# A DRAIN of GpSimd behind two of the 32 experts' scatters

## The diff under test

After the scatters of experts 13 and 26, on both branches of the flag, GpSimd executes one DRAIN. Nothing else is changed.

```diff
@@ -1270,6 +1270,8 @@
                         scatter(e, 1, P, 16, True)
                     with eng.Else():
                         scatter(e, 0, 64, 32, True)
+                    if e in (13, 26):
+                        eng.drain()
 
             @block.tensor
             def _(eng):
```

## The computation

```python
x = x + _L0_attn_ref(_layernorm(x), Wq, Wk, Wv, Wo)            # x is 1 x 2048 x 512
x = x + _L0_ffn_ref(_layernorm(x), w_cls, bias, w_gate_up, w_down)

# _moe_forward: E = 32 experts, 32 zero experts, K = 8, CAP = 256, SCALE = 1.5
scores = jax.nn.softmax(logits, axis=-1)
_, topk_idx = jax.lax.top_k(scores + bias[None, :], K)
w = w / (w.sum(-1, keepdims=True) + EPS) * SCALE
gu = jnp.einsum('ech,ehf->ecf', buf, w_gate_up)                 # buf: tokens gathered by expert
g, u = jnp.split(gu, 2, axis=-1)
act = jax.nn.silu(g) * u
y = jnp.einsum('eci,eih->ech', act, w_down)
out = routed_out * (1.0 + w_z.sum(-1, keepdims=True))
```

## The kernel as it stood

| what | value |
|---|---|
| time, median of 3 runs | 958.33 us (957.64 to 958.46) |
| profiled execution: time | 956.62 us |
| profiled execution: span | 954.7 us |
| PE busy | 909.0 us (95%), 4432 instructions |
| DVE busy | 772.3 us (81%) |
| ACT busy | 503.3 us (53%) |
| POOL (GpSimd) busy | 475.7 us (50%), 395 instructions |
| gathers, L1240, in the experts stage | 64, mean 1187 ns, 75.9 us |
| scatters, L1250 | 39, mean 1684 ns, 65.7 us |
| idle of POOL before the scatters | 40.9 us, of which 29.4 us until an earlier scatter landed |

### Profiler output for the unedited kernel

The page is one execution under the profiler, slowest core; times in us unless marked ns, Lnnn a source line. Parts: engine busy times, 40 slices in busy tenths (PEclk is TensorE's granted clock), DMA queues, the critical chain, the costliest instruction groups (busy, mean ns, idle before and its releaser), DMA issues. The chain is left out here.

```text
span 954.7 us, 14619 instructions
## 1 busy us (share of the span) xinstructions
PE 909.0 (95%) x4432; PEld 737.1 (77%) x4432; DVE 772.3 (81%) x1843; ACT 503.3 (53%) x867; POOL 475.7 (50%) x395
## 2 busy tenths in 40 slices
PE   5899999999999999999999999999998999999995
PEld 3677888888888888888877888888875767767784
DVE  6988888888888888888987777777766789888882
ACT  5455555556545554465556222333223588787782
POOL 1466766667666676666650000000002767676852
PEclk9999999999999999999999999999999999999998
DMA  9011111111111111111185477443217889899942
GB/s 316 7 34 50 39 53 59 45 50 42 59 50 46 49 54 47 50 45 40 58 307 171 143 275 260 162 136 131 94 47 275 233 267 336 253 297 317 327 61 40
DMA packets 67367, 127.05 MB, mean 133 GB/s; under 512 B 12072, under 2 KB 14504, under 8 KB 65232
## 3 DMA queue, kind: packets, MB, share of 16 engines
q1 hardware_dynamic: 58144, 114.67, 34.4%
q0 software_dynamic: 9136, 11.31, 6.6%
HBM read 106.53 MB, written 32.90 MB: 146 GB/s over the span
## 5 line engine op out<-in xcount | busy, mean ns | idle before, releaser
L615 POOL TENSOR_TENSOR a_t<-a_t 128x512 f32<-128x512 f32 x80 | 105.0, 1313 | 98.7 <-DVE a_t L378 98.7
L624 POOL TENSOR_TENSOR a_fQ<-a_fQ,a_den 128x512 f32<-128x512 f32 x64 | 88.0, 1374 | 71.8 <-DVE a_den L416 71.8
L213 PE MATMUL a_PQ<-w_h,a_xT_h 128*128 128x512 f32 x384 | 108.0, 404 | 7.7 <-DVE w_l L365 7.7
L1093 POOL TENSOR_SCALAR r_vr<-r_mv 128x1 f32<-128x1 f32 x16 | 8.4, 524 | 195.8 <-DVE r_mv L918 195.8
L802 PE MATMUL r_PY<-w_h,r_o_h 128*128 128x512 f32 x256 | 105.0, 410 | 0.0
L213 PE MATMUL a_PQ<-w_l,a_xT_h 128*128 128x512 f32 x384 | 104.3, 394 | 0.0
L213 PE MATMUL a_PQ<-w_h,a_xT_l 128*128 128x512 f32 x384 | 103.6, 392 | 0.0
L802 PE MATMUL r_PY<-w_h,r_o_l 128*128 128x512 f32 x256 | 100.5, 393 | 0.0
L412 DVE CUSTOM_DVE_ANT_0 a_m<-a_fQ,a_z 128x128 f32<-128x128 f32 x256 | 100.3, 444 | 0.0
L1240 POOL DMA_INDIRECT m_xg<-xn2d,si x64 | 75.9, 1187 | 48.7 <-DVE m_xg L1377 17.5
L802 PE MATMUL r_PY<-w_l,r_o_h 128*128 128x512 f32 x256 | 99.8, 390 | 0.0
(11 more groups left out here) (190 smaller groups left out, 2266.4 us busy)
## 6 DMA issues: line engine op xcount, KB each, us to landing
oT<-a_o SPq DMA_DIRECT2D x64, 256.0 KB, 2.4
v_l<-in_wgu SPq DMA_DIRECT2D x32, 512.0 KB, 6.3
raw<-in_wgu SPq DMA_DIRECT2D x24, 512.0 KB, 5.8
v_l<-oT SPq DMA_DIRECT2D x11, 1024.0 KB, 7.3
v_l<-in_wd SPq DMA_DIRECT2D x16, 512.0 KB, 6.9
raw<-in_wd SPq DMA_DIRECT2D x12, 512.0 KB, 5.8
v_h<-oT SPq DMA_DIRECT2D x5, 1024.0 KB, 6.7
out<-r_x SPq DMA_DIRECT2D x18, 256.0 KB, 2.0
```

The source lines that it names most:

```text
L213: last = eng.matmul(bank[:, :], a[:, k, :], w[:, 4 * i + k, :], start=s == 0 and k == 0, stop=s == 2 and k == 3)
L615: eng.tensor_tensor(t1[:, r % 2, :], t1[:, r % 2, :], t2[:, r % 2, :], ALU.add).then_inc(sm["xr"], 1)
L624: eng.tensor_tensor(q, q, den[:, n % 2, :].unsqueeze(2).broadcast_to([P, 4, P]), ALU.mult).then_inc(sm["fs"], 1)
```

## Forecast, written ahead of the run

TensorE was taken to set the pace in the experts stage, with the last scatter ending its chain; the added DRAINs summed to 0 to 0.3 us, a gain behind that scatter being possible. Forecast 958.1 us, range 956.0 to 959.9.

## On the chip

The edit hardly moved the run time (-0.32%).

| | before | after |
|---|---|---|
| time, median of 5 runs | 958.32 us (957.64 to 958.46) | 955.2 us (954.49 to 955.77) |
| span of the profiled execution | 954.7 us | 953.3 us |
| closing DRAIN of GpSimd | 7.87 us | 4.03 us |
| end of the last scatter to end of span | 6.5 us | 2.6 us |

The ratio is 0.9968 with a 95% interval of 0.9953 to 0.9983: the kernel is 3.1 us faster.

A forecast was written before the change was run, and what follows sets the result against it.

The forecast's parts named there:

- nothing of the change lies on the path that sets the end: End of the experts stage: last chain is TensorE m_PY, ScalarE m_y, last scatter ending at 948.23; sum 0 to 0.3 us.
- The gain that it allowed as a possibility: Behind the last scatter: closing DRAIN cut by at most 2 to 3 us, giving 956 us; faster by over 0.2%, chance 0.2.
- The length of the halts: Each added DRAIN on GpSimd: a few tenths of a us, or 2.49 to 4.26 us if it waits for the scatter's landing.
- behind expert 26 the DRAIN would be hidden by the next scatter's wait: Behind expert 26: no gathers left, next scatter must wait for the landing anyway, so the DRAIN there is hidden.
- GpSimd's lag does not reach the end: Experts stage: delayed gathers are for an expert about eight ahead, GpSimd has idle time, lag gone after a few experts.
- The way to slower: Experts stage: scatters 4 us late delay weight loads, TensorE waits some 3 us, 961 us; slower by over 0.2%, chance 0.16.

## Review

### Why the prediction was wrong

**What made the kernel faster.** The program could not end before GpSimd's closing DRAIN did, and an earlier DRAIN of GpSimd takes over a part of its work. Before, the closing DRAIN found 103 indirect DMAs issued since GpSimd's last DRAIN and ended 4.60 us behind the last packet of GpSimd's DMA queue, with every engine idle. With DRAINs behind experts 13 and 26 it finds 6 and ends 0.64 us behind it: 3.96 us less at the very end, and the time fell by 3.1 us (interval 1.6 to 4.5). The two added DRAINs found 61 and 36 indirect DMAs and ended 2.86 and 1.86 us behind the last packet; TensorE worked for most of that time (2.54 of 2.80 us and 1.32 of 1.90 us). The time followed the end of the closing DRAIN: with one DRAIN alone, behind expert 13, 20 or 26, it ended 2.11, 1.21 and 0.61 us behind the last packet, and the kernel was faster by 1.75, 3.05 and 4.01 us by the medians. Nothing was gained ahead of it: from the first gather to the end of the last scatter it took 214.4 us before and 215.8 after. A DRAIN put directly ahead of the closing one took 7.91 us, left 47 ns to the closing one and changed the time by nothing (ratio 1.0, 0.999 to 1.0009), and waits for landed scatters in place of the two DRAINs changed nothing either (ratio 1.0004, 0.9995 to 1.0013).

**The step that failed: that nothing of the change lies on the path that sets the end.** The prediction took the end of the chain of waits, the last scatter at 948.23 us, as the end of the path, and summed to 0 to 0.3 us. The span ran on to 954.7, and the path ran with it, through the closing DRAIN. The chain's last piece was already the block's end in GpSimd's queue (`POOLq L1208`, cut off at 948.23 us); the view of that line shows a DRAIN of 7872 ns there.

**The gain that it allowed as a possibility was real, and under-sized.** It said that if the closing DRAIN grows with the transfers since the last one, at most 2 to 3 us would go, and gave faster a chance of 0.2. The condition held. The size was off because the landing of the last scatter was put at 2.5 to 4.3 us, from GpSimd's idle times between scatters; those contain the wait for the next `y`. The scatters at 933.60 and 939.27 us, ahead of which it read 2.49 and 4.26 us, came 0.8 us behind the end of ScalarE's `y` (932.77 and 938.45), while the last packet ahead of the second had moved by 936.85. The landing of the last scatter itself took 1.64 us, and 4.60 of the 6.5 us were DRAIN. So the closing DRAIN lost 3.96 us where at most 2 to 3 were allowed.

**The length of the halts was under-sized.** It said some tenths of a us, or 2.49 to 4.26 us if the DRAIN waits for the landing. Behind expert 13 GpSimd was idle for 8.55 us: 4.9 us until its last packet, then 2.86 us of DRAIN, and the way to the next instruction. The DRAIN waits for the landing, in a stretch in which the DMA engines are full (share 1.02 from 851.5 to 856.4 us), and adds its own part on top.

**That behind expert 26 the DRAIN would be hidden by the next scatter's wait was right in outcome only.** GpSimd was idle for 4.86 us there. The last packet had moved at 932.65 us and the `y` of expert 27 had been there since 929.56, but the DRAIN ran on to 934.51, and the next scatter began at 935.71. So the DRAIN did hold this scatter back, and the five behind it made that good: the last one began 0.8 us behind the end of its own `y`, at 949.25 us.

**That GpSimd's lag does not reach the end held for experts 20 and 26, within the noise, and not quite for expert 13.** With a DRAIN behind expert 20 or 26 alone the time fell by about what the closing DRAIN lost (3.05 us for 3.39, and 4.01 for 3.99), the second with a halt of 9.2 us. With one behind expert 13 alone the closing DRAIN lost 2.49 us and the time fell by at most 2.1 by its interval, so some tenths of a us or more were paid inside the stage. Where is not shown: from 870 to 890 us TensorE was busy for 18.31 and 18.34 us in the two kernels with a DRAIN behind expert 13, for 18.75 us with one behind expert 31, but also for only 18.48 us with one behind expert 26, which comes later than that stretch.

**The way to slower, late loads of weights that cost TensorE 3 us, did not come at these places.** SyncE's waits for scatters ahead of its loads did grow, from 62.1 us in all and 7.3 at the longest to 74.4 and 11.2, but no idle time of TensorE from 740 us on ended with a load of weights. The kernel can get slower by another way: with one DRAIN behind expert 29 the last scatter ended at 956.55 us and the time was 959.49 us (ratio 1.0013, 1.0002 to 1.0023), since in the 6.6 us behind the last packet TensorE had only 1.79 us of work left, and the last two scatters had to wait.

### What to carry to other kernels

Look at what stands between the last instruction of the chain and the end of the span, and ask for the DRAINs in the queues by name: they are in no group of the page's costs, and this one was 7.87 us long. Where GpSimd issues many DMAs, a DRAIN of its own some experts before the end moves part of the closing one to where other engines are busy; 3 to 4 us of 958 were to be had from one such line. It has to stand early enough that its halt (5 to 10 us here) is made good, and late enough that few transfers follow.

### What was not expected of the hardware

GpSimd's DRAIN has a part, after all packets of its queue have moved, that grew by 0.0408 us for each indirect DMA since the last DRAIN, over seven counts from 2 to 84. What it counts is open: 0.464 us per 1000 packets fits the same readings as well. The line also meets 103 transfers at the end of the program, but 97 and 101 transfers in single DRAINs behind experts 26 and 29 lie 1.5 to 2.2 us above it, 103 with gathers of 64 rows 2.1 us above it, and 135, 32 of them tiny, 2.1 us below it. So neither the number of transfers nor that of packets is the whole of it. The time since the last DRAIN isn't either: the kernel before, the one with 64-row gathers and the one with tiny DMAs began their gathers at 733.9 to 734.1 us and ended their closing DRAIN at 954.5, 956.5 and 954.7 us, with 4.60, 6.70 and 3.79 us of this part. VectorE's work is not what adds the 2 us, since it had 0.42 us of it left in 6.6 us behind expert 29. The kernels with 64-row gathers and with tiny DMAs were measured once each. The Trainium skill, "DMA: Bandwidth & Descriptors", section "SWDGE vs HWDGE vs iDMA", says that GpSimd writes the descriptors of its DMAs into rings in SBUF. That the DRAIN tidies up such rings, and that the jumps come from where it stands in them, would fit, but no run here shows it.
